# Softmax row sums by a product with ones in their own bank, and one division in the layout of the output

### What does this kernel compute?

```python
q, k, v = (qkv[:, :, 0], qkv[:, :, 1], qkv[:, :, 2])
q = rmsnorm(q, q_norm_w)
k = rmsnorm(k, k_norm_w)
q_r, k_r = apply_rope3d(q[..., :ROPE_DIM], k[..., :ROPE_DIM], positions)
...
attn = jnp.einsum('bnhd,bmhd->bhnm', q, k) * scale
attn = jax.nn.softmax(attn, axis=-1)
o = jnp.einsum('bhnm,bmhd->bnhd', attn, v).reshape(B, N, C)
o = o @ proj_w.T + proj_b
x = x + g_msa * o
```

### What was edited?

The weighed values of all eight heads of a half now go to one set of 256 columns of bank V: `vz` is zero except for the 16 value columns of each head, which lie in the first 16 of 32 for even heads and in the last 16 for odd heads, and the even and the odd head of a pair accumulate into the same 32 rows. A second series of matmuls, with a constant `oh0` of ones and zeros in place of the values, puts the denominators into bank R in the same layout, 256 columns for each g. ScalarE copies V to `osb`; VectorE takes the reciprocal of 256 columns of R and multiplies `osb` with it in place. Both transposes are gone. Some small tiles get memory of their own, and a few semaphores change.

```diff
-        vt, vd, rinv = sb("vt", [P, 512]), sb("vd", [P, NTOK]), sb("rinv", [P, 16])
+        rinv = sb("rinv", [P, NTOK])
...
-                pe.wait_ge(vt_ok.sem, vt_ok.at(n - 1, g + 1))
-                bank = (V, R)[g]
+                pe.wait_ge(o_ok.sem, o_ok.at(n, g))
+                pe.wait_ge(ot_ok.sem, ot_ok.at(n - 1, g + 1))
                 for hh in range(2):
                     for kt in range(TT):
                         for q in range(4):
                             hd = 8 * g + 2 * q + hh
-                            ins = mm(bank[32 * q:32 * q + 32, hh * NTOK:(hh + 1) * NTOK], vz[:, n % 2, kt, hd, :],
-                                     prob(n, hd)[:, kt * NTOK:(kt + 1) * NTOK], start=(kt == 0), stop=(kt == TT - 1))
+                            mm(V[32 * q:32 * q + 32, 0:NTOK], vz[:, n % 2, kt, hd, :], prob(n, hd)[:, kt * NTOK:(kt + 1) * NTOK],
+                               start=(hh + kt == 0), stop=(hh + kt == 2))
+                for hh in range(2):
+                    for kt in range(TT):
+                        for q in range(4):
+                            ins = mm(R[32 * q:32 * q + 32, g * NTOK:(g + 1) * NTOK], oh0[:, hh, :], prob(n, 8 * g + 2 * q + hh)[:, kt * NTOK:(kt + 1) * NTOK],
+                                     start=(hh + kt == 0), stop=(hh + kt == 2))
                 ins.then_inc(av_full.sem, 1)
...
-            g.memset(vz[:, :, :, :, :], 1.0).then_inc(s_zero, 1)
+            g.memset(vz[:, :, :, :, :], 0.0).then_inc(s_zero, 1)
...
-                    for t in range(TT):
-                        a.copy(vz[:, n % 2, t, :, 0:16], bank[:, t * D:(t + 1) * D].rearrange("p (h c) -> p h c", c=16)).then_inc(v_ok.sem, 1)
+                    for hh in range(2):
+                        for t in range(TT):
+                            ins = a.copy(vz[:, n % 2, t, :, :].rearrange("p (u h) c -> p u h c", h=2)[:, :, hh, 16 * hh:16 * hh + 16],
+                                         bank[:, t * D:(t + 1) * D].rearrange("p (u h c) -> p u h c", h=2, c=16)[:, :, hh, :])
+                        ins.then_inc(v_ok.sem, 1)
...
+                    if u == 0:
+                        for m in first(b):
+                            keep_weighed(m, 1)
...
+                        for m in first(n):
+                            keep_weighed(m, 0)
...
             def normalise(n, g):
-
                 dve.wait_ge(av_full.sem, av_full.at(n, g + 1))
-                v.transpose(vt[:, :], (V, R)[g][:, :]).then_inc(vt_ok.sem, 1)
-                dve.wait_ge(vt_ok.sem, vt_ok.at(n, g + 1))
-                blocks = vt[:, :].rearrange("p (h b c) -> p b h c", h=2, c=32)
-                r = rinv[:, :].rearrange("p (b h) -> p b h", h=2)
-                v.reciprocal(r, blocks[:, :, :, 16]).then_inc(rc_ok.sem, 1)
+                dve.wait_ge(o_ok.sem, o_ok.at(n, g + 1))
+                to = osb[:, o_tile(n, g), :]
+                v.reciprocal(rinv[:, :], R[:, g * NTOK:(g + 1) * NTOK]).then_inc(rc_ok.sem, 1)
                 dve.wait_ge(rc_ok.sem, rc_ok.at(n, g + 1))
-                v.tensor_tensor(vd[:, :].rearrange("p (b h c) -> p b h c", h=2, c=16), blocks[:, :, :, 0:16], bcast(r, 3, 16), ALU.mult).then_inc(dv_ok.sem, 1)
-                dve.wait_ge(dv_ok.sem, dv_ok.at(n, g + 1))
-                v.transpose(osb[:, o_tile(n, g), :], vd[:, :]).then_inc(ot_ok.sem, 1)
+                v.tensor_tensor(to, to, rinv[:, :], ALU.mult).then_inc(ot_ok.sem, 1)
```

More of the change, by code:

```diff
@@ L127, in build @@
         sel0 = sb("sel0", [P, 4, P], F32R)
+        oh0 = sb("oh0", [P, 2, 32])
         negm, negb = sb("negm", [P, 2, TT]), sb("negb", [P, 2, 2, TT])
@@ L131, in build @@
         nmT = sb("nmT", [P, 2, NTOK], F32R)
-        vt, vd, rinv = sb("vt", [P, 512]), sb("vd", [P, NTOK]), sb("rinv", [P, 16])
-        mhalf = sb("mhalf", [P, TT])
+        rinv = sb("rinv", [P, NTOK])
+        mhalf = sb("mhalf", [P, 32])
         held = sb("held", [P, 1])
@@ L140, in build @@
         wqk = sb("wqk", [P, 2, 16])
+        cT = sb("cT", [P, FT, NB])
+        cact = sb("cact", [P, FT, NB])
+        idsum = sb("idsum", [P, 32])
         w_raw, w_first, cs, sq, qfull, m2, hss, hr, hn, qk_even = era(
@@ L150, in build @@
         wmod = [w_raw[:, L, :].rearrange("p (k n) -> p k n", k=FT) for L in range(2)]
-        cT, cact = (th[:, 16 * i:16 * i + 16].rearrange("p (k b) -> p k b", k=FT) for i in range(2))
-        idsum = th[:, 32:64]
         flat = pt[:, :, :].rearrange("p a b -> p (a b)")
@@ L171, in build @@
         w2_in = sem("w2_in")
-        s_ident, s_zero, s_half, s_sums, s_sel = (sem(x) for x in ("s_ident", "s_zero", "s_half", "s_sums", "s_sel"))
+        s_ident, s_zero, s_half, s_sums, s_sel, s_hot = (sem(x) for x in ("s_ident", "s_zero", "s_half", "s_sums", "s_sel", "s_hot"))
         hr_step, trig_step, trig_red, trig_sin, trig_done = sem("hr_step"), sem("trig_step"), sem("trig_red"), sem("trig_sin"), sem("trig_done")
@@ L188, in build @@
         pta_ok, ptd_ok = count("pta_ok", 0, 8), count("ptd_ok", 0, 8)
-        av_full, o_ok = count("av_full", 2, 8), count("o_ok", 0, 8)
+        av_full, o_ok = count("av_full", 2, 8), count("o_ok", 2, 8)
         wh_ok, wl_ok, hh_ok, hl_ok = sem("wh_ok"), sem("wl_ok"), count("hh_ok", 0, 1), count("hl_ok", 0, 1)
         pj_full, dn_full, hid_full = count("pj_full", 0, 1), count("dn_full", 0, 1), count("hid_full", 0, 1)
-        vt_ok, rc_ok, dv_ok, ot_ok = (count(x, 2, 0) for x in ("vt_ok", "rc_ok", "dv_ok", "ot_ok"))
+        rc_ok, ot_ok = count("rc_ok", 2, 0), count("ot_ok", 2, 0)
         xr_ok, pjg_ok, x2_ok, x2b_ok = count("xr_ok", 1), count("pjg_ok", 1), count("x2_ok", 1), count("x2b_ok", 0, 1)
@@ L439, in weigh_second @@
                 pe.wait_ge(o_ok.sem, o_ok.at(n, u))
-                if n == NB:
-                    pe.wait_ge(vt_ok.sem, vt_ok.at(NB - 1, 1))
                 for kt in range(TT):
@@ L463, in project_second @@
                     pe.wait_ge(a_ok.sem, a_ok.at(n - 1, 1))
-                    pe.wait_ge(vt_ok.sem, vt_ok.at(NB, 0))
+                    pe.wait_ge(ot_ok.sem, ot_ok.at(NB, 0))
                 for k in range(KO[1]):
@@ L508, in _ @@
             pe.wait_ge(s_sel, 1)
+            pe.wait_ge(s_hot, 2)
             for n in range(-2, PASSES + 2):
@@ L668, in spread1 @@
                 pool.wait_ge(ms1.sem, ms1.at(n, 1))
-                g.tensor_tensor(rstd[:, :], msq[:, :], mhalf[:, :], ALU.pow).then_inc(rs1.sem, 1)
+                g.tensor_tensor(rstd[:, :], msq[:, :], mhalf[:, 0:TT], ALU.pow).then_inc(rs1.sem, 1)
             def spread2(n):
                 pool.wait_ge(ms2.sem, ms2.at(n, 1))
-                g.tensor_tensor(rstd2[:, :], msq2[:, :], mhalf[:, :], ALU.pow).then_inc(rs2.sem, 1)
+                g.tensor_tensor(rstd2[:, :], msq2[:, :], mhalf[:, 0:TT], ALU.pow).then_inc(rs2.sem, 1)
             def gated_bias(n):
@@ L762, in _ @@
             a.activation(cact[:, :, :], cT[:, :, :], ACT.Tanh, scale=0.5).then_inc(c_tanh, 1)
-            act.wait_ge(s_sums, 3)
+            act.wait_ge(s_sums, 2)
             a.copy(sel0[:, :, :], bcast(idsum[:, 8:12], 2, P)).then_inc(s_sel, 1)
@@ L950, in _ @@
             v.tensor_tensor(idsum[:, 12:16], ident[:, 0:4], ident[:, 32:36], ALU.add).then_inc(s_sums, 1)
-            v.tensor_tensor(idsum[:, 16:20], ident[:, 64:68], ident[:, 96:100], ALU.add).then_inc(s_sums, 1)
-            dve.wait_ge(s_sums, 2)
+            v.tensor_tensor(idsum[:, 16:20], ident[:, 64:68], ident[:, 96:100], ALU.add)
+            v.memset(oh0[:, :, :], 0.0).then_inc(s_hot, 1)
+            dve.wait_ge(s_hot, 1)
             v.tensor_tensor(idsum[:, 8:12], idsum[:, 12:16], idsum[:, 16:20], ALU.add).then_inc(s_sums, 1)
+            for i in range(2):
+                ins = v.memset(oh0[:, i, 16 * i:16 * i + 16], 1.0)
+            ins.then_inc(s_hot, 1)
             dve.wait_ge(c_tanh, 1)
```

### What does the profiler show before the change?

How to read it: one execution, slowest core, us unless ns; L and a number is a source line. 1 busy time by engine, 2 the same in 40 slices (tenths; PEclk the granted TensorE clock), 3 DMA queues, 4 the chain that set the end, 5 groups by cost and what they waited for, 6 DMA issues and landing times.

```text
span 934.2 us, 16923 instructions
## 1 busy us (share of the span) xinstructions
PE 832.1 (89%) x6288; PEld 648.2 (69%) x6288; DVE 608.1 (65%) x1504; ACT 433.5 (46%) x1142; POOL 140.7 (15%) x137
## 2 busy tenths in 40 slices
PE   3747789898999988878998999999999999999997
PEld 1325557766676766667876788788787887887775
DVE  4785886969788674765665567666665665664710
ACT  2225434353343444534544654646557457466421
POOL 1221222111122021101100101011110110110111
PEclk8778879999999999999999999999999999999999
DMA  8240000000000000000010101001001000010001
GB/s 308 84 186 2 11 2 1 19 1 19 14 5 18 2 18 4 14 1 2 18 46 9 62 1 36 1 2 35 1 6 30 1 35 2 1 35 1 14 22 34
DMA packets 12543, 25.70 MB, mean 28 GB/s; under 512 B 2040, under 2 KB 7184, under 8 KB 11952
## 3 DMA queue, kind: packets, MB, share of 16 engines
q1 hardware_dynamic: 12464, 24.63, 7.9%
HBM read 22.46 MB, written 2.16 MB: 26 GB/s over the span
## 4 chain that ended last, share of the span: by engine, by line
PE 67%; DVE 19%; issue 5%; ACT 5%; DVEq 0%; POOL 0%; POOLq 0%; ACTq 0%
PE T L483 9%; PE T L340 8%; PE V L445 6%; PE T L363 6%; PE R L466 6%; PE R L500 6%; PE T L352 6%; DVE nm L1051 4%; PE T L382 4%; PE T L319 3%; PE T L491 2%; ACT pt L820 2%; ACT pt L810 2%; PE R L483 2%; DVE negm L1057 1%
## 5 line engine op out<-in xcount | busy, mean ns | idle before, releaser
L820 ACT ACTIVATE pt<-T,negb 128x256 f32<-128x256 f32 x256 | 117.8, 475 | 58.6 <-DVE negb L1060 58.5
L483 PE MATMUL T<-h,ffn 128*128 128x256 f32 x576 | 135.3, 386 | 5.5 <-DVE dg L1178 3.4
L1082 DVE TENSOR_TENSOR qk<-T,qk 128x512 fp32r<-128x512 f32 x64 | 44.3, 692 | 129.4 <-ACT qk L786 129.4
L483 PEld LDWEIGHTS T<-h,ffn 128*128 128x128 f32 x576 | 107.8, 192 | 23.1 <-issue 8.1
L340 PE MATMUL T<-hx,w_high 128*128 128x256 f32 x512 | 108.5, 295 | 4.1 <-issue 2.2
L810 ACT ACTIVATE pt<-T 128x512 f32<-128x512 f32 x128 | 66.1, 604 | 94.9 <-PE T L416 94.9
L832 ACT COPY osb<-V 128x256 f32<-128x256 f32 x64 | 23.9, 373 | 162.0 <-PE V L445 161.5
L1051 DVE TENSOR_REDUCE nm<-T 128x2 f32<-128x512 f32 x128 | 79.4, 682 | 29.7 <-PE T L393 25.8
L1069 DVE TENSOR_SCALAR pt<-pt,rinv 128x256 f32<-128x256 f32 x256 | 95.5, 436 | 2.2
L1057 DVE TENSOR_REDUCE negm<-T 128x2 f32<-128x512 f32 x128 | 82.0, 681 | 17.1 <-PE T L352 17.0
L340 PEld LDWEIGHTS T<-hx,w_high 128*128 128x128 f32 x512 | 84.7, 192 | 4.6 <-issue 4.4
(11 more groups left out here) (143 smaller groups left out, 1426.9 us busy)
## 6 DMA issues: line engine op xcount, KB each, us to landing
g<-gates SPq DMA_DIRECT2D x24, 256.0 KB, 3.4
w_raw<-in_W_qkv SPq DMA_DIRECT2D x1, 3072.0 KB, 10.2
X<-in_x SPq DMA_DIRECT2D x8, 256.0 KB, 10.3
ffn<-in_W SPq DMA_DIRECT2D x2, 1024.0 KB, 6.3
out<-X SPq DMA_DIRECT2D x8, 256.0 KB, 2.5
w_raw<-in_adaT SPq DMA_DIRECT2D x2, 768.0 KB, 5.9
w_raw<-in_W_mod SPq DMA_DIRECT2D x2, 768.0 KB, 8.3
wo<-in_W_out SPq DMA_DIRECT2D x1, 1024.0 KB, 12.3
```

What stands on the lines that cost most here:

```text
L483: ins = mm(bank[:, j * NTOK:(j + 1) * NTOK], ws[:, k, c:c + P], h2[:, k, :], start=(k == 0), stop=(k == FT - 1))
L820: ins = a.activation(weight(n, 2 * u + hh)[:, c], bank[:, c], ACT.Exp, bias=negb[:, u % 2, hh, t:t + 1], scale=SCALE[1], accum_out=rsum[:, ...
```

### How fast was the old version?

| | |
|---|---|
| time, median of 3 runs | 937.07 us (935.94 to 939.46) |
| profiled execution, its own time | 935.94 us |
| span of the profile | 934.2 us, 16923 instructions |
| TensorE matmuls busy | 832.1 us, 89% |
| VectorE busy | 608.1 us, 65% |
| ScalarE busy | 433.5 us, 46% |
| GpSimd busy | 140.7 us, 15% |
| mean granted TensorE clock | 0.966 of full speed |

### Did it help?

The kernel now needs 1.7% more time.

The changed kernel takes 953.25 us (median of 4 runs, 951.05 to 954.02), the kernel before 936.51 us beside it. The ratio of the runs is 1.017, 95% interval [1.014, 1.020], so it is 1.7% slower; the medians differ by 16.7 us. The spans of the two profiles differ by 950.1 - 934.2 = 15.9 us.

A forecast was written before the change was run, and what follows sets the result against it. The prediction took TensorE to bound the first block, busy 37.02 of 40.00 us. Eight passes' leftover gave 10 us; weighing roomier end passes and the early low clock, it took 9.5 us: 937.1 + 9.5 = 946.6 us, range 941 to 954 us.

The forecast's parts named there:

- TensorE gains more work than it has free time: First block, steady pass: TensorE gains 3.86 us against 2.98 us free, so even without gaps it needs 40.88 us.
- A series takes 1.93 us: TensorE, first block: a row-sum series costs as much as a value series, 1.93 us; two per pass add 3.86 us.
- The long reciprocal: VectorE, each half: reciprocal of 256 elements per partition estimated at 1.93 us by slope; VectorE grows about 0.5 us per half.
- 1.3 us per pass is left over: TensorE, first block: added series fill the 0.85 and 1.17 us gaps, leaving about 1.3 us; eight passes give 10 us.
- The first and last passes have more room: First block's first and last passes: more room for the added work than in steady passes; no separate size given.
- VectorE's extra half microsecond: First block: VectorE's maxima come 0.5 us later, making part of the 1.3 us left over in a pass.
- The low clock stretches the added work early on: Early in the kernel: the low clock lengthens the added work; no separate size given.
- The way to the other side: Freed VectorE paces, reciprocal about 0.4 us, each half saves 1 us, row sums hide: 931 us; faster by over 0.5%: 0.04.

### Why the direction was right and the size was not

The main cause is the second series of matmuls for the row sums. TensorE was already the fullest engine of the first block (37.02 of 40 us busy). The kernel before with nothing but its value series doubled, VectorE untouched, took 951.65 us, 14.8 us more; the changed kernel without the row sums of seven of its eight passes took 941.20 us instead of 953.25 us. The second cause is the reciprocal of 256 columns, 1.749 us: cut to 32 columns (350 ns), with the row sums in place, the kernel took 945.21 us, 8.0 us less. With both cuts it took 931.70 us. The account is then 936.9 us before, -5.2 us for all the rest of the change with a short reciprocal (VectorE without its transposes, ScalarE with more copies, the row sums of the first pass), +13.5 us for the row sums of the other seven passes, +8.0 us for the long reciprocal. The two last terms depend on the order of the steps: without the row sums the long reciprocal costs 9.5 us.

The predicted 946.6 us lay 6.65 us under the measured 953.25 us, inside the range of 941 to 954 us but near its edge. That it was inside is in part luck: the passes up to the last two of the block cost less than was reckoned, the end of the block far more, and the two errors have opposite signs. Point by point:

- TensorE gains more work than it has free time, so the first block gets slower: right. Its free time in a 40 us window fell from 2.98 to 0.65 us, and the gaps of 1.17 and 0.85 us that VectorE's maxima and gated sum had ended closed.
- A series takes 1.93 us, so a pass gains 3.86 us: slightly too much. From the start of a value series to the next work the time rose from 1.87 to 3.59 us, 1.72 us per series, as one series begins before the last matmuls of the other are through. A pass was also 40.54 us long, not 40 us.
- The long reciprocal takes about 1.93 us and VectorE grows by 0.5 us per half (eight heads of a pass): right in kind, 1.749 us and 0.35 us. The extrapolation from 4 and 16 elements to 256 was 10% off.
- Of the added work 1.3 us per pass is left over once the gaps are filled, and eight passes give 10 us: this step failed. A steady pass grew by only 0.80 us (40.54 to 41.34 us). The end of the first block paid the rest: from the first value series of pass 6 to the end of the span 10.95 us was added, where the step has 2.6 us for two passes. Between that series and the attention scores of the second block behind the gap of 5 us, 10.3 us were added: 6.9 us are the four added series at their full length, about 2.6 us the low clock, and the rest longer waits. With the value series doubled in passes 2 to 4 alone the kernel took 940.38 us (+3.6 us for six series), in the last two, 6 and 7, alone 945.84 us (+9.0 us for four).
- The first and last passes have more room: right for the first two, which grew by 1.0 us together, wrong for the last. TensorE is less busy there, but its gaps end by a chain that begins with its own earlier work. Work added ahead of such a chain moves the gap and doesn't fill it: 2.21 us stayed 2.20 us, and 5.19 us became 5.50 us. The chain of work ahead of the latter leaves TensorE at 402.6 us and runs over ScalarE and VectorE to 421.33 us.
- VectorE's extra half microsecond is part of the 1.3 us: mis-sized. At the hand-over between the blocks the reciprocal stands on the chain itself, ahead of the output projection and ahead of the maxima of the second block. With 32 columns the two gaps fell from 2.09 to 0.70 us and from 5.50 to 4.11 us.
- The low clock stretches the added work early on: the clock was reckoned with for the start alone, and there it was higher than before, 0.94 against 0.85 from 100 to 140 us, in one profile of each. It also acted at the end: the output projection took 3.51 us instead of 1.97 us and the last value series 3.27 us instead of 1.93 us, with granted clocks of 0.83 in their 10 us windows. That is 2.9 us in two groups, though the kernel before lost 1.5 us at another place between them where the changed one ran at full clock. With the short reciprocal both groups ran at full clock, but so did other kernels behind gaps of the same length, and with both cuts the last value series took 3.42 us, so which part of the change lowered the clock stays open.
- The way to the other side, that with a reciprocal of only 0.4 us the row sums hide and the time is 931 us: not so. Its condition was set up: with a reciprocal of 350 ns the kernel took 945.21 us. The row sums don't hide in a freed VectorE; the 931.70 us came only when those of seven passes were left out as well.

The row sums are not dear for being narrow. The Trainium skill, "TensorEngine Tiling (Array Packing)", section "Theoretical Speedup", gives up to 4x for a side of at most 32, and the trace agrees: 32 records of products with 32 columns of weights took 1.93 us, 8 records of the feed-forward part with 128 columns 1.97 us, four times as many in the same time.

### What carries over to other kernels?

Ones beside the values gave the denominators for nothing, in matmul columns that ran anyway; to move them into a series of their own doubles that series, and on the fullest engine this is only as cheap as its gaps. Look at what ends a gap before counting it as room: a wait for another engine's own backlog can be filled, a wait for the answer to one's own earlier instruction only moves. A steady pass is not eight passes: price the hand-over between two stages by its own chain. And compute a reciprocal before its result is spread over a layout: 16 elements per partition took 253 ns, 256 took 1749 ns.

### What did the hardware show beyond that?

The reciprocal's price is by the element: 32 columns took 350 ns and 256 took 1749 ns, (1749 - 350) / 224 = 6.2 ns each, while a multiply of 256 elements took 426 ns in all. The Trainium skill, "VectorE: DVE Perf Modes", section "First, the fixed hardware budget", says that the reciprocal is an iterative divide with a repeat count of 8 on the first slices of the pipe. The trace agrees that it is far slower per element than a multiply; it doesn't show the count.

Where the clock falls at the end of the first block was not to be foreseen from the gaps. The projection took 3.51 us behind a gap of 2.09 us in the changed kernel, but 1.97 us behind a gap of 2.12 us in the one without the row sums, and 3.54 us in the one with passes 2 to 4 doubled. Over the ten windows of 10 us from 340 to 440 us the mean granted clock was 0.97 in the kernel before, with the short reciprocal, and without the row sums, but 0.91 in the changed kernel and also in the fastest one, with both cuts, and 0.92 in the kernel before with every value series doubled, where the long reciprocal isn't there at all. Each is read from one profile. So the clock is part of what the end of the first block costs, but that the reciprocal or the row sums cause its falls is not shown.

Over the whole span the clock hardly differs: 0.965 in the changed kernel's profile and 0.966 before, as the changed kernel gained near its start what it lost at the end. Of full speed 0.035 x 950.1 = 33.3 us and 0.034 x 934.2 = 31.8 us were not granted, so by this estimate the clock makes 1.5 us of the difference. Single runs let the two cuts be compared in the same way. The fastest run of the changed kernel, at a mean clock of 0.967, took 951.05 us; with the short reciprocal two runs at 0.966 and 0.967 took 947.15 and 945.50 us, and without the row sums two runs at 0.968 took 939.67 and 940.72 us. By these few runs at nearly the same clock, the reciprocal keeps 4 to 6 us of its 8.0 us, and the row sums 10 to 11 us of their 12.0 us.
